# A mixed attention and expert kernel: the tiles' second product in six passes, the mask added by VectorE, one cast moved to ScalarE

**Profile.** One profiled execution on the slowest core, in us unless ns is written; L12 is line 12 of the kernel. 1 busy time (PEld: TensorE's weight loads), 2 busy tenths in 40 slices (PEclk: granted clock), 3 DMA queues, 4 the chain that ended last, 5 costly groups with the idle time before them and its releaser, 6 DMA issues.

```text
span 659.9 us, 14086 instructions
## 1 busy us (share of the span) xinstructions
PE 617.2 (94%) x4104; PEld 553.7 (84%) x4104; DVE 480.3 (73%) x1206; ACT 423.1 (64%) x1054; POOL 426.8 (65%) x463
## 2 busy tenths in 40 slices
PE   7699887999999999999999999999999999988895
PEld 4478776899999998999999899999999999877774
DVE  6359666577787777778777777777787877678885
ACT  3532334677777877777787777788777776444432
POOL 3570576886669766687767866787766874386500
PEclk9989999799999999999999999999999999989998
DMA  4799942667665676666666666556666402322201
GB/s 171 224 360 342 337 162 100 222 202 216 195 210 171 190 217 196 188 206 192 190 204 187 194 204 209 184 170 210 204 197 203 141 17 66 97 79 73 57 21 52
DMA packets 77630, 116.46 MB, mean 176 GB/s; under 512 B 6856, under 2 KB 48776, under 8 KB 77576
## 3 DMA queue, kind: packets, MB, share of 16 engines
q1 hardware_dynamic: 74504, 107.42, 51.9%
q0 software_dynamic: 3072, 8.39, 4.0%
HBM read 86.69 MB, written 29.10 MB: 175 GB/s over the span
## 4 chain that ended last, share of the span: by engine, by line
PE 60%; DVE 13%; SPq 9%; issue 5%; POOL 5%; ACT 4%; DMA 2%; DVEq 0%; ACTq 0%
PE bank L569 49%; DVE probT_r L1316 5%; SPq L357 5%; POOL x_slots L507 5%; PE bank L805 3%; SPq L325 2%; DVE acc L1367 2%; PE bank L795 2%; ACT probT_r L984 2%; DMA x_slots<-zeros 2%; DVE hT_r L1394 1%; PE bank L702 1%; PE bank L796 1%; PE bank L785 1%; PE bank L784 1%
## 5 line engine op out<-in xcount | busy, mean ns | idle before, releaser
L519 POOL TENSOR_TENSOR wup_r<-wup,wup_r 128x704 fp32r<-128x704 f32 x91 | 155.0, 1703 | 88.7 <-ACT wup_r L1030 88.7
L569 PE MATMUL bank<-wup_r,xT_r 128*128 128x352 f32 x546 | 106.2, 330 | 0.0
L569 PE MATMUL bank<-xnT_r,wqk_r 128*128 128x512 f32 x384 | 102.7, 403 | 3.6 <-DVE v_r L1309 1.5
L569 PEld LDWEIGHTS bank<-wup_r,xT_r 128*128 128x128 f32 x546 | 88.0, 189 | 2.1
L569 PEld LDWEIGHTS bank<-xnT_r,wqk_r 128*128 128x128 f32 x384 | 68.6, 188 | 18.8 <-issue 5.8
L526 POOL TENSOR_TENSOR wdn_lo<-wdn,wdn_r 128x256 fp32r<-128x256 f32 x91 | 67.3, 739 | 26.0 <-ACT wdn_r L1038 23.2
L569 PE MATMUL bank<-kT_r,qT_r 128*128 128x256 f32 (+2 forms) x384 | 80.2, 337 | 1.2 <-DVE probT_r L1316 1.2
L965 ACT ACTIVATE prob<-bank,nmaxs 128x128 f32<-128x128 f32 (+3 forms) x128 | 66.6, 525 | 15.7 <-DVE nmaxs L1304 15.3
L1030 ACT ACTIVATE wup_r<-wup 128x704 fp32r<-128x704 f32 x91 | 72.7, 799 | 4.3 <-issue 4.3
L569 PE MATMUL bank<-probT_r,v_r 128*128 128x256 f32 (+2 forms) x390 | 72.6, 326 | 1.4 <-DVE probT_r L1316 1.4
L529 POOL TENSOR_TENSOR wdn_r<-wdn,wdn_r 64x256 fp32r<-64x256 f32 x91 | 66.7, 732 | 0.0
(11 more groups left out here) (159 smaller groups left out, 1375.7 us busy)
## 6 DMA issues: line engine op xcount, KB each, us to landing
wup<-w_up SPq DMA_DIRECT2D x91, 352.0 KB, 3.4
wdn<-w_down SPq DMA_DIRECT2D x91, 256.0 KB, 3.3
x_t<-x_slots SPq DMA_DIRECT2D x45, 256.0 KB, 2.8
y_slots<-y_sb SPq DMA_DIRECT2D x45, 256.0 KB, 2.6
x_slots<-zeros SPq DMA_DIRECT2D x11, 768.0 KB, 8.0
wqk_in<-w_qk SPq DMA_DIRECT2D x16, 257.0 KB, 3.3
x_slots<-zeros SPq DMA_DIRECT2D x5, 640.0 KB, 8.1
wv_in<-w_v SPq DMA_DIRECT2D x8, 256.0 KB, 3.7
```

What stands on the lines that cost most here:

```text
L519: pool.tensor_tensor(wup_r[:, LO, s % SPLITS, :], wup[:, s % RING, :], value(wup_r[:, HI, s % SPLITS, :]), ALU.subtract).then_inc(e_up, 1)
L569: ins = pe.matmul(out_, stationary(a), moving(b), start=first and m == 0, stop=last and m == 2)
```

**Old kernel.**

| | before |
|---|---|
| median of 3 runs | 659.15 us (657.2 to 660.63) |
| the profiled execution | 661.69 us, span 659.9 us |
| TensorE busy | 617.2 us (94%), 4104 matmuls |
| weight loads of TensorE busy | 553.7 us (84%) |
| VectorE busy | 480.3 us (73%) |
| ScalarE busy | 423.1 us (64%) |
| GpSimd busy | 426.8 us (65%) |
| granted TensorE clock, share of full speed | 0.983 |

**Reference program.**

```python
x = L0_attn_query
xn = _layernorm(x)
# attention, per head
logits = q @ k.T * HEAD_SIZE ** -0.5
logits = logits - 1e10 * (1 - causal_mask)
attn = softmax(logits) @ v
out = attn @ w_o + b_o
# experts, per expert e
gu_e = xn @ w13_e.T
h = silu(gu_e[:, :I]) * gu_e[:, I:]
acc = acc + cw_e[:, None] * (h @ w2_e.T)
# a shared expert of 704 hidden values, gated, is added
x = x + out + shared + sparse
```

**Modification.** The second product contracts 2 x 88 hidden values, each half in three passes, so the weights need no double rows: GpSimd makes their low part in one operation over 88 partitions, and VectorE writes the hidden values in one operation (the factor 0.5 moves to the copy of the result). For units 3 to 25 VectorE adds the mask to the score banks and TensorE leaves the mask products out. The high part of the weighted values oT is cast by ScalarE in all units. In ScalarE's program tanh goes ahead of the cast of the next up weights; in VectorE's, the hidden values go ahead of the low parts of the weights and of the maxima.

```diff
-I0 = 112
-I1 = I - I0
-HID_COLS = I0 + 2 * I1
+IH = I // 2
...
+def masked_by_vector(u):
+    return not isinstance(u, int) or 2 < u <= MIXED_END
...
-                    pool.tensor_tensor(wdn_lo[:, s % SPLITS, :], wdn[:, s % RING, 0:D],
-                                       value(wdn_r[:, s % SPLITS, 0:D]), ALU.subtract)
-                    rest = wdn_r[0:I1, s % SPLITS, D:2 * D]
-                    pool.tensor_tensor(rest, wdn[0:I1, s % RING, D:2 * D], value(rest), ALU.subtract).then_inc(e_dn, 1)
+                    pool.tensor_tensor(wdn_r[:, LO, s % SPLITS, :], wdn[:, s % RING, :],
+                                       value(wdn_r[:, HI, s % SPLITS, :]), ALU.subtract).then_inc(e_dn, 1)
...
-                    three(banks[S_BANKS[bank]][:, at:at + keys], lambda a: qT_r[:, a, q * P:(q + 1) * P],
-                          lambda a: kT_r[:, a, 0:keys], first=q != 1, last=False)
+
+                    ins = three(banks[S_BANKS[bank]][:, at:at + keys], lambda a: qT_r[:, a, q * P:(q + 1) * P],
+                                lambda a: kT_r[:, a, 0:keys], first=q != 1, last=masked_by_vector(u) and q != 0)
                     blocks = (0, 2, 1, 1)[q]
-                    if blocks:
+                    if masked_by_vector(u):
+                        if blocks:
+                            ins.then_inc(a_s, 1)
+                    elif blocks:
                         pe.matmul(banks[S_BANKS[bank]][:, at + q * P:at + (q + blocks) * P], identb[:, :],
                                   maskb[:, None, :].to_broadcast([P, blocks, P]), start=False, stop=True).then_inc(a_s, 1)
...
-                    to = banks[Y_BANK][:, b * D:(b + 1) * D]
-                    three(to, lambda a: hT_r[:, b, a, 0:P],
-                          lambda a: (wdn_r[:, w, 0:D], wdn_lo[:, w, :])[a], last=False)
-                    pe.matmul(to, hT_r[:, b, LO, P:2 * P], wdn_r[:, w, D:2 * D], start=False, stop=False)
-                    pe.matmul(to, hT_r[:, b, HI, P:2 * P], wdn_r[:, w, D:2 * D], start=False, stop=True).then_inc(e_y, 1)
+                    for c in range(2):
+                        ins = three(banks[Y_BANK][:, b * D:(b + 1) * D], lambda a: hT_r[:, b, a, c * P:(c + 1) * P],
+                                    lambda a: wdn_r[:, a, w, c * D:(c + 1) * D], c == 0, c == 1)
+                    ins.then_inc(e_y, 1)
...
@@ ScalarE: step
+                tanh(n, s)
                 up_high(n, s + 3)
-                tanh(n, s)
...
+                tanh(n, s + 1)
                 up_high(n, s + 4)
-                tanh(n, s + 1)
                 result(n, s)
...
+                tanh(n, s + 2)
                 up_high(n, s + 5)
-                tanh(n, s + 2)
                 result(n, s + 1)
...
+                result(n, s + 2)
                 up_high(n, s + 6)
-                result(n, s + 2)
                 if following:
                     exps(u + 1, (j + 1) % 2, (3,))
+                if now and in_mixed(u):
+                    attended_high(u)
...
@@ VectorE
             def largest_scores(u, b, of):
+                if masked_by_vector(u):
+                    for q in of:
+                        blocks = (0, 2, 1, 1)[q]
+                        if blocks:
+                            _, bank, at, _ = SCORES[q]
+                            dve.wait_ge(a_s, 3 * u + 1 + bank)
+                            diagonal = banks[S_BANKS[bank]][:, at + q * P:at + (q + blocks) * P].rearrange(
+                                "p (r n) -> p r n", r=blocks)
+                            dve.tensor_tensor(diagonal, diagonal, maskb[:, None, :].to_broadcast([P, blocks, P]),
+                                              ALU.add).then_inc(a_masked, 1)
                 for q, bank, at, _ in SCORES:
                     if q in of:
                         dve.wait_ge(a_s, 3 * u + 1 + bank)
+                        if masked_by_vector(u):
+                            dve.wait_ge(a_masked, 3 * (u - 3) + 1 + bank)
...
-                if in_mixed(u):
-                    dve.tensor_copy(oT_r[:, HI, :], banks[G1][:, :]).then_inc(a_oth, 1)
-                    dve.wait_ge(a_oth, u + 1)
-                else:
-                    dve.wait_ge(a_oth_act, u - MIXED_END + 1)
+                dve.wait_ge(a_oth, u + 1)
...
+                    dve.tensor_tensor(hid[:, b, :], sil[:, b, :], banks[H_BANK][:, I:2 * I], ALU.mult).then_inc(e_hid, 1)
...
+                if in_mixed(u):
+                    hidden(n, s + 1)
                 if now:
                     weights_low(u, 1)
                     weights_low(u, 2)
                     one_over_sums(u, j)
-                hidden(n, s + 1)
...
+                hidden(n, s + 2)
                 if following:
                     largest_scores(u + 1, (j + 1) % 2, (0, 1))
-                hidden(n, s + 2)
-                if following:
                     largest_scores(u + 1, (j + 1) % 2, (2,))
                     largest_scores(u + 1, (j + 1) % 2, (3,))
```

More of the change, by code:

```diff
@@ L202, in layer_kernel @@
         region.close()
-        wdn = sb("wdn", [P, RING, 2 * D])
+        wdn = sb("wdn", [IH, RING, 2 * D])
         region = ExitStack()
@@ L211, in layer_kernel @@
         oT_r = sb("oT_r", [P, 2, SEQ], F32R)
-        hT_r = sb("hT_r", [P, 2, 2, 2 * P], F32R)
+        hT_r = sb("hT_r", [IH, 2, 2, 2 * P], F32R)
         xT_r = sb("xT_r", [P, 2, 2, HC * P], F32R)
@@ L238, in layer_kernel @@
         wup_r = sb("wup_r", [P, 2, SPLITS, HC * 2 * I], F32R)
-        wdn_r = sb("wdn_r", [P, SPLITS, 2 * D], F32R)
-        wdn_lo = sb("wdn_lo", [P, SPLITS, D], F32R)
+        wdn_r = sb("wdn_r", [IH, 2, SPLITS, 2 * D], F32R)
         sil = sb("sil", [P, 2, I])
-        hid = sb("hid", [P, 2, HID_COLS])
-        sb("rest_of_region", [P, SPLITS * D - 2 * (HID_COLS - I)])
+        hid = sb("hid", [P, 2, I])
         region = ExitStack()
@@ L307, in layer_kernel @@
             sem("a_" + n) for n in ("s", "mx", "max", "exp", "tp", "pth", "pt", "pv", "oth", "ot"))
+        a_masked = sem("a_masked")
         a_rs, a_out, a_acc, pad_rdy = sem("a_rs"), sem("a_out"), sem("a_acc"), sem("pad_rdy")
-        a_oth_act = sem("a_oth_act")
         block = ctx.enter_context(nc.Block())
@@ L794, in turn_hidden @@
                         pe.wait_ge(e_hT, i)
-                    pe.transpose(banks[T_BANK][:, 0:P], hid[:, s % 2, 0:P], ident[:, :])
-                    pe.transpose(banks[T_BANK][:, P:2 * P], hid[:, s % 2, I0:HID_COLS], ident[:, :]).then_inc(e_hTp, 1)
+                    for c in range(2):
+                        ins = pe.transpose(banks[T_BANK][0:IH, c * P:(c + 1) * P],
+                                           hid[:, s % 2, c * IH:(c + 1) * IH], ident[:, :])
+                    ins.then_inc(e_hTp, 1)
             def turn_tokens(n, s):
@@ L987, in attended_high @@
                 act.wait_ge(a_pv, u + 1)
-                act.wait_ge(a_out, 2 * u)
-                act.activation(oT_r[:, HI, :], banks[G1][:, :], ACT.Copy).then_inc(a_oth_act, 1)
+                if due(u):
+                    act.wait_ge(a_out, 2 * u)
+                act.activation(oT_r[:, HI, :], banks[G1][:, :], ACT.Copy).then_inc(a_oth, 1)
             def last_attended_high(g):
@@ L1010, in hidden_high @@
                         act.wait_ge(e_y, i - 1)
-                    act.activation(hT_r[:, s % 2, HI, :], banks[T_BANK][:, 0:2 * P], ACT.Copy).then_inc(e_hTh, 1)
+                    act.activation(hT_r[:, s % 2, HI, :], banks[T_BANK][0:IH, 0:2 * P], ACT.Copy).then_inc(e_hTh, 1)
             def tokens_high(n, s):
@@ L1037, in down_high @@
                         act.wait_ge(e_y, i - SPLITS + 1)
-                    act.activation(wdn_r[:, s % SPLITS, :], wdn[:, s % RING, :], ACT.Copy).then_inc(e_dnh, 1)
+                    act.activation(wdn_r[:, HI, s % SPLITS, :], wdn[:, s % RING, :], ACT.Copy).then_inc(e_dnh, 1)
             def result(n, s):
@@ L1048, in result @@
                         act.wait_ge(bias_part_rdy, NH)
-                    act.activation(y_sb[:, k, :], banks[Y_BANK][:, (s % 2) * D:(s % 2 + 1) * D], ACT.Copy).then_inc(e_yc, 1)
+                    act.activation(y_sb[:, k, :], banks[Y_BANK][:, (s % 2) * D:(s % 2 + 1) * D], ACT.Copy, scale=0.5).then_inc(e_yc, 1)
             def step(u, j, n):
@@ L1323, in attended @@
             def attended(u):
-                dve.wait_ge(a_pv, u + 1)
-                if due(u):
-                    dve.wait_ge(a_out, 2 * u)
-                if in_mixed(u):
-                    dve.tensor_copy(oT_r[:, HI, :], banks[G1][:, :]).then_inc(a_oth, 1)
-                    dve.wait_ge(a_oth, u + 1)
-                else:
-                    dve.wait_ge(a_oth_act, u - MIXED_END + 1)
+                dve.wait_ge(a_oth, u + 1)
                 dve.tensor_tensor(oT_r[:, LO, :], banks[G1][:, :], value(oT_r[:, HI, :]), ALU.subtract).then_inc(a_ot, 1)
@@ L1393, in hidden_low @@
                     dve.wait_ge(e_xTh, at_most(i + 3, TILES))
```

(8 more changed lines are left out.)

**After the run.** Change in run time: -0.43%.

The changed kernel takes 657.10 us (median of 14 runs), the kernel before 658.99 us in the same series; the ratio is 0.9957 with a 95% interval of 0.9943 to 0.9972, some 2.8 us less by the ratio. The forecast was 664 us and slower; it is faster, by a little under half a per cent.

What follows compares the result with a forecast made beforehand. The prediction took TensorE as the bound: 10.9 us for the sixth pass, less 7 for masks and 6.2 for the ended wait, plus some 7 of new waits, about +5 us; forecast 664 us, range 655 to 673 us.

Steps and rivals of the forecast that it cites:

- What bounds the kernel: Between 125 and 536 us TensorE was taken as the bound, idle only for the second tile's hidden values, 6.2 us in all.
- The sixth pass: In the second product on TensorE, one more pass per tile was to cost 91 x 0.12 = 10.9 us.
- The masks: Mask products leaving TensorE in 23 units were to save about 0.3 us per unit, 7 us.
- The wait that goes: TensorE's 0.43 us wait before the turn of the second tile's hidden values was to end, saving up to 6.2 us.
- The cause named for it: Tanh ahead of the next weights' cast, and hidden values ahead of the weights' low parts, should end the 0.43 us wait.
- The new waits: A maximum 1.4 us later was to cost 0.3 us per unit at the fourth tile, as much at casts; some 7 us.
- The sum of the new waits: 0.3 us per unit at the fourth tile and as much again at oT and query casts, written as some 7 us.
- the balance: Sum of TensorE's sixth pass, masks and ended wait, 10.9 - 7 - 6.2, about -2 us; with new waits about +5 us.
- the strongest way to the other side: Engines absorb the later maximum in idle time, no new wait: 656 us, or 654 us; chance of faster 0.21.
- Two readings that the sum does not use: On VectorE: the third tile's hidden values now stand ahead of the last maximum; its summed work hardly rises.

**Why the prediction was wrong.**

The main cause of the gain: the time that TensorE loses between its products, nearly all of it in waits for the hidden values of the expert tiles, fell from 10.0 to 4.1 us in the 22 units from unit 2 to unit 24. This 5.9 us outweighs what TensorE's own work grew by, a sixth pass of 10.3 us less mask products of 7.2 us. 5.9 - 3.1 = 2.8 us, and the units became 2.88 us shorter (427.54 to 424.66 us). Two words below: the stream is TensorE's products back to back, without waits; a turn is the transpose of a tile's hidden values by TensorE.

- **What bounds the kernel, TensorE's stream plus its waits for hidden values: right.** With the new order alone all listed waits for hidden values went, and the kernel took 648.97 us where the one before took 659.77 in the same series.
- **The sixth pass at 0.12 us a tile, 10.9 us over 91 tiles: right** as a price of the stream. Two kernels with hardly a late step, one with five and one with six passes, differ by 427.8 - 417.5 = 10.3 us in 88 tiles, 0.117 us each; 88 rows instead of 128 do not shorten a pass.
- **The masks at 0.3 us per unit, 7 us: right** as stream: a unit takes 19.43 us with the mask products and 19.12 us without them. But with nothing but the mask put back on TensorE the changed kernel took 660.24 us, only 3.1 us more than 657.10: the rest of the saving is lost again, most of it in waits behind VectorE's adds.
- **The wait that goes, "worth up to 6.2 us": mis-sized, and the first step that failed.** I took the idle time that the profile lists. Idle starts where the modelled end of the matmul before lies, and back-to-back matmuls overlap their ends: one product of six passes is listed with 0.88 us but steps 0.72 us from its start to the next. So in the unit looked at a listed idle of 0.18 us was 0.33 us in the step to the second tile's turn and 0.06 us in the next. All 22 units together lost 10.0 us, with 6.3 us listed. That a lone matmul does not hide its drain while a stream of them does is what the Trainium skill says in "TensorE: Matmul & The Clock Gate", section "Step-by-step: what each phase is for"; the traces here fit that, with 0.33 us lost where 0.18 us was listed.
- **The cause named for it, the new order: half right.** In the kernel before, the order alone ends the wait. In the changed kernel it makes hardly a difference: with the old order put back it took 657.37 us, with 5.2 us lost against 4.1. Six passes alone, in the old order, already cut the waits from 10.0 to 4.6 us, since the sixth pass gives VectorE 0.12 us more in a unit, and one hidden operation of 0.34 us replaces two that took 0.47 us together; over 22 units the two make 5.5 us.
- **The new waits of some 7 us: mis-sized, and the second step that failed.** The mechanism was right: in an ordinary unit the last maximum starts 2.33 us after the start of the last scores' product where it was 0.96 us, 1.4 us later as forecast, and this takes the room ahead of the fourth tile's turn, from 1.1 us to 0.05 us. But it runs over in nine units only, five of them with listed idle, and the late turns cost 3.3 us, 0.15 us a unit where I had put 0.3. As much again that I expected at the oT cast and the query cast did not come: the products that need them stand in no list of waits and start on time. Another 0.9 us went where I had nothing: in three units the next query product starts late, and the profile shows nothing that it waited for. With five passes and their two hidden operations put back the fourth turn was late in every unit, some 17 us in all, and the kernel took 659.04 us. So the sixth pass, with the one hidden operation that goes with it, costs nothing as long as the mask is on VectorE; it fills what would be a wait.
- **The sum of the new waits was wrong by itself.** 0.3 us per unit at the fourth turn and as much again at the two casts make 0.6 us, 13.8 us in 23 units; the 7 us that I wrote hold only one of the two. With both, the balance would have come to +11.5 us, farther from the measured time.
- **Two readings that the sum does not use were off.** The third tile's hidden values stood ahead of the last maximum before the change too; what is new is that they stand ahead of the first. And VectorE's busy time did not rise but fell, from 480.3 to 465.6 us.

Put together, I forecast 10.9 - 7 - 6.2 + 7, about +5 us; it was 10.3 - 7.2 - 10.0 + 4.1 = -2.8 us. The case that I gave as the strongest way to the other side, 656 us, is near the time by luck and not by its reasons: new waits did come, and a larger old one went.

What stays open: why nine units in the changed kernel run over and the others do not. Six of them are every fourth unit, and the other three each follow one of these. In one of the six VectorE stood idle 0.46 us between a mask add and the maximum behind it, in others it did not, and no run separates why. The three late query products open the programs of units 12, 16 and 20, where the kernel begins a new round of its four-unit loop or leaves it; no run shows what holds them up. Nor was the oT cast by ScalarE tried by itself; in the changed kernel with the mask on TensorE, which has that cast, no listed wait was left.

**What to carry to other kernels.**

Price a wait on a pipelined engine by the step between starts, with the wait and without it, not by its listed idle time: here 6.3 us of listed idle were 10.0 us. Work taken off the bounding engine pays only where the engine that takes it over has room ahead of the next hand-over. With six passes and the new order the same mask move was worth 3 us; with five passes it was worth nothing in the old order, and in the new order, together with the oT cast, it made the 22 units 10.2 us longer (417.5 to 427.7 us). And test the parts of a combined change one by one: the new order alone was worth 11 us, four times the whole.

**What the runs showed of the hardware.**

Busy time says little of TensorE's headroom here: from 126 to 500 us it was listed as busy for 368.19 of 374 us before and for all 374.00 us with the new order alone, a rise of 1.6%, while the units went from 427.5 to 417.5 us, 2.3% less. The Trainium skill warns of this in "Perfetto Trace Analysis", section "Identifying the Most-Contended Engine": pipelined matmuls make their busy share a bad measure of how near a kernel is to its limit. The traces agree, with 1.6% against 2.3%.
